# Mixing, routing and scattering as one batched stage in a graph layer with experts

**Trace summary.** How to read it: one execution, slowest core, us unless ns; L and a number is a source line. 1 busy time by engine, 2 the same in 40 slices (tenths; PEclk the granted TensorE clock), 3 DMA queues, 4 the chain that set the end, 5 groups by cost and what they waited for, 6 DMA issues and landing times. The chain is left out here.

```text
span 2468.9 us, 46972 instructions
## 1 busy us (share of the span) xinstructions
PE 2007.9 (81%) x12040; PEld 1691.6 (69%) x12040; DVE 1718.9 (70%) x4348; ACT 1029.5 (42%) x2164; POOL 1349.0 (55%) x1295
## 2 busy tenths in 40 slices
PE   5999678998988999989897860008999999999996
PEld 4888556666666666666665750008999999999995
DVE  4888577777777777777776983115667767767764
ACT  3555233333333333333332441205555555555553
POOL 1333267777777777777771225723445445445444
PEclk8999868888888888798887775558999999999998
DMA  6222366666666676766763544226676766776775
GB/s 193 89 89 90 109 173 194 194 193 189 195 194 195 193 195 187 200 194 190 196 194 107 142 145 140 103 85 181 183 190 173 189 185 173 186 194 171 184 193 143
DMA packets 249311, 414.21 MB, mean 168 GB/s; under 512 B 48166, under 2 KB 171116, under 8 KB 249156
## 3 DMA queue, kind: packets, MB, share of 16 engines
q1 hardware_dynamic: 184900, 257.78, 33.9%
q0 software_dynamic: 64384, 156.14, 25.8%
HBM read 342.42 MB, written 73.02 MB: 168 GB/s over the span
## 5 line engine op out<-in xcount | busy, mean ns | idle before, releaser
L612 POOL DMA_INDIRECT edge_G<-node_table,edge_idx x784 | 748.9, 955 | 245.5 <-issue 235.5
L887 PE MATMUL edge_O<-edge_G,edge_oh 128*128 128x264 f32 x1568 | 475.4, 466 | 0.0
L1586 POOL TENSOR_TENSOR ffn_w_low<-ffn_w_whole,ffn_w_high 114x1536 fp32r<-114x1536 f32 x55 | 192.6, 3503 | 418.0 <-ACT ffn_w_high L1753 418.0
L887 PEld LDWEIGHTS edge_O<-edge_G,edge_oh 128*128 128x128 f32 x1568 | 356.2, 234 | 75.6 <-issue 0.5
L851 PE MATMUL edge_R<-edge_erw,edge_oht 128*128 128x32 f32 x1582 | 223.1, 298 | 91.0 <-ACT edge_oht L785 90.8
L851 PEld LDWEIGHTS edge_R<-edge_erw,edge_oht 128*128 128x128 f32 x1582 | 215.4, 217 | 112.7 <-issue 87.2
L812 ACT ACTIVATE edge_W<-edge_q 128x56 f32<-128x56 f32 x112 | 24.8, 221 | 612.6 <-DVE edge_q L717 612.6
L1753 ACT ACTIVATE ffn_w_high<-ffn_w_whole 128x1368 fp32r<-128x1368 f32 x165 | 228.9, 1387 | 75.4 <-DMA ffn_w_whole<-in_w2T 73.5
L1698 DVE TENSOR_TENSOR ffn_h_low<-ffn_h,ffn_h_high 114x512 fp32r<-114x512 f32 x162 | 190.1, 1173 | 76.1 <-ACT ffn_h_high L1778 76.1
L732 DVE TENSOR_TENSOR edge_G<-edge_G,edge_W 128x1792 f32<-128x1792 f32 x112 | 225.5, 2014 | 0.2 <-ACT edge_W L812 0.2
L1601 POOL DMA_INDIRECT out_x<-ffn_y,ffn_tags x108 | 182.3, 1688 | 24.9 <-issue 23.2
(11 more groups left out here) (297 smaller groups left out, 5798.9 us busy)
## 6 DMA issues: line engine op xcount, KB each, us to landing
edge_dstb<-in_dst_cols SPq DMA_DIRECT2D x114, 448.0 KB
ffn_w_whole<-in_w1T SPq DMA_DIRECT2D x56, 684.0 KB, 8.6
ffn_w_whole<-in_w3T SPq DMA_DIRECT2D x56, 684.0 KB, 6.7
ffn_w_whole<-in_w2T SPq DMA_DIRECT2D x56, 684.0 KB
aggregate<-edge_osum SPq DMA_DIRECT2D x112, 132.0 KB, 2.5
ffn_xr<-rows_by_expert SPq DMA_DIRECT2D x56, 258.0 KB, 7.1
edge_G<-node_table,edge_idx POOLq DMA_INDIRECT x784
node_table<-proj_proj POOLq DMA_DIRECT2D x50, 144.0 KB, 2.1
```

What stands on the lines that cost most here:

```text
L612: pool.indirect_dma_start(G[:, b, t, :], None, table, bass.IndirectOffsetOnAxis(idx[:, half, b, t:t + 1], 0)).then_inc(gathered[b], 16)
L887: pe.matmul(pO[c][:, 0:AGG], oh[:, c, t, :], G[:, b, t, 0:AGG], start=(t == 0), stop=False)
L1586: pool.tensor_tensor(w_low[2][:, b, :, :], w_whole[2][:, :, :], w_high[2][:, b, :, :].bitcast(F32), ALU.subtract).then_inc(w_low_ok[2], 1)
```

**Starting point.**

| what | from the profile |
|---|---|
| time of the profiled execution / its span | 2470.79 us / 2468.9 us |
| busy share: TensorE, VectorE, ScalarE, GpSimd | 81%, 70%, 42%, 55% |
| first stage, about | 0 to 280 us, granted clock 0.98 |
| edges, about | 280 to 1318 us |
| mixing, about | 1330 to 1473 us, granted clock 0.74 |
| routing, about | 1474 to 1499 us |
| scatters issued | 1499.8 to 1628 us |
| experts, about | 1638 us to the end |

**Reference program.**

```python
xn = _layernorm(x, axis=-1)
x = x + _L0_gnn_ref(xn, ..., src, dst) + _L0_mix_ref(xn[None], w_qkv, w_out, b_out)[0]
x = x + _L0_ffn_ref(_layernorm(x, axis=-1)[None], router_w, w1, w2, w3)[0]
# graph: rst = segment_sum(feat_src[src] * softmax over the edges of a node, dst)
# mix:   out = q @ (k^T v) / N;  out @ w_out.T + b_out   (k, v normalised per head)
# experts:
logits = flat @ router_w.T
probs = jax.nn.softmax(logits, axis=-1)
topk_probs, topk_idx = jax.lax.top_k(probs, TOP_K)
topk_probs = topk_probs / (jnp.sum(topk_probs, axis=-1, keepdims=True) + 1e-09)
out = jnp.einsum('ne,nec->nc', gates, y)     # y: silu(x w1) * (x w3) through w2
```

**Modification.** The bias is now added to x on GpSimd in the first stage, and the sum goes to DRAM; mixing reads it from there. Mixing, routing and scattering become one function, unrolled over the 50 tiles, with three buffers for the loads. After tiles 17, 31, 43 and 49 a batch of tiles (16, 14, 12, 8) is routed, and GpSimd scatters that batch while later tiles are mixed. Ranks within an expert are carried from batch to batch by a scan along the tiles. ScalarE writes the normalised rows straight into the rows to be scattered. The first part of the output is written from SyncE's queue, batch by batch, in place of at the start of routing.

```diff
+    xb_d = nc.dram_tensor("x_with_bias", [NP, DIM], F32).ap()
...
+        bias, xb = sb("bias", [P, DIM]), sb("xb", [P, 2, DIM])
+        bias_in = sem("bias_in")
+        biased, xb_stored = sems("biased"), sems("xb_stored")
...
         def _(sp):
             def load(i, b):
                 sp.wait_ge(xn_ok[b], i)
+                sp.wait_ge(biased[b], i)
                 hold(sp)
                 sp.dma_start(xt[:, b, :], x[ds((2 * i + b) * P, P), :]).then_inc(x_in[b], 16)
...
+            sp.dma_start(bias[:, :], b_out.to_broadcast([P, DIM])).then_inc(bias_in, 16)
...
         @block.gpsimd
         def _(pool):
+            pool.wait_ge(bias_in, 16)
             @turns(pool, TURNS)
             def _(i):
                 for b in range(2):
                     t = 2 * i + b
+                    pool.wait_ge(x_in[b], 16 * i + 16)
+                    pool.wait_ge(xb_stored[b], 16 * i)
+                    pool.tensor_tensor(xb[:, b, :], xt[:, b, :], bias[:, :], ALU.add).then_inc(biased[b], 1)
+                    pool.wait_ge(biased[b], i + 1)
+                    hold(pool)
+                    pool.dma_start(xb_d[ds(t * P, P), :], xb[:, b, :]).then_inc(xb_stored[b], 16)
                     pool.wait_ge(xT_ok[b], i + 1)
                     pool.dma_start(xnT_d[ds(t, 1), :, :].rearrange("o p n -> (o p) n"),
                                    xT[:, b, :, :].rearrange("p k n -> p (k n)")).then_inc(xT_stored[b], 16)
...
                     pool.dma_start(table[ds(t * P, P), :], proj[:, b, 0:ROW]).then_inc(proj_stored[b], 16)
                     pool.dma_start(er_table[ds(t * P, P), :], proj[:, b, ROW:WID]).then_inc(proj_stored[b], 16)
             for b in range(2):
+                pool.wait_ge(xb_stored[b], 16 * TURNS)
...
-            combine(nc, x, xnT_d, agg_d, mix, b_out, router, ident, eps_col, x2, xn, logits)
-            route(nc, xn, x2, logits, sent_d, counts, out)
+        combine_and_route(nc, xb_d, xnT_d, agg_d, mix, router, ident, eps_col, sent_d, counts, out)
...
+def combine_and_route(nc, xb_d, xnT_d, agg_d, mix, router, ident, eps_col, sent_d, counts, out):
...
+    E, B = EXPERTS, 3
+    BATCHES = ((0, 16), (16, 30), (30, 42), (42, NT))
...
+        def batch_due(t):
+            for k, (t0, t1) in enumerate(BATCHES):
+                if min(t1 + 1, NT - 1) == t:
+                    return k
+            return None
...
+            def load(t):
+                b = t % B
+                if t >= B:
+                    sp.wait_ge(xa_ok, t - B + 1)
+                    sp.wait_ge(mixed, t - B + 1)
+                sp.dma_start(ag[:, b, :], agg_d[t * P:t * P + P, :]).then_inc(tile_in[b], 16)
+                sp.dma_start(xT[:, b, :], xnT_d[t:t + 1, :, :].rearrange("o p n -> (o p) n")).then_inc(tile_in[b], 16)
+                sp.dma_start(xb[:, b, :], xb_d[t * P:t * P + P, :]).then_inc(tile_in[b], 16)
+            begun = 0
+            def begin_output(t0, t1):
+                nonlocal begun
+                whole = min(t1, NODES // P)
+                sp.wait_ge(x2_ok, t1)
+                sp.dma_start(out[t0 * P:whole * P, :].rearrange("(w p) d -> p w d", p=P), x2[:, t0:whole, :]).then_inc(out_begun, 16)
+                begun += 1
+                if whole < t1:
+                    sp.dma_start(out[whole * P:NODES, :], x2[0:NODES - whole * P, whole, :]).then_inc(out_begun, 16)
+                    begun += 1
+            sp.dma_start(rw[:, :, :], router.rearrange("(k p) e -> p k e", p=P)).then_inc(rw_in, 16)
+            for t in range(NT):
+                load(t)
+                for t0, t1 in BATCHES:
+                    if t == t1 + B:
+                        begin_output(t0, t1)
+            begin_output(*BATCHES[-1])
...
+            for k, (t0, t1) in enumerate(BATCHES):
+                pool.wait_ge(slots_ok, 3 * k + 3)
+                pool.wait_ge(copied, 2 * t1)
+                hold(pool)
+                for t in range(t0, t1):
+                    for c in range(2):
+                        pool.indirect_dma_start(sent_d, bass.IndirectOffsetOnAxis(slot_i[:, t, c:c + 1], 0), rows[:, t, c, :], None,
+                                                bounds_check=E * CAP - 1, oob_is_err=False).then_inc(sent, 16)
+            pool.wait_ge(sent, 32 * NT)
...
+            def weight_sums(t):
+                dve.wait_ge(tile_in[t % B], 48 * (t // B) + 48)
+                dve.tensor_scalar(den[:, t % B, :], ag[:, t % B, DIM:AGG], 1e-30, None, ALU.max).then_inc(den_ok, 1)
+            def inverse_sums(t):
+                dve.wait_ge(den_ok, t + 1)
+                dve.reciprocal(rden[:, t % B, :], den[:, t % B, :]).then_inc(rden_ok, 1)
+            def graph_part(t):
+                b = t % B
+                dve.wait_ge(rden_ok, t + 1)
+                dve.tensor_tensor(gr[:, b, :].rearrange("p (h d) -> p h d", h=GHEADS), ag[:, b, 0:DIM].rearrange("p (h d) -> p h d", h=GHEADS),
+                                  rden[:, b, :].rearrange("p (h o) -> p h o", o=1).to_broadcast([P, GHEADS, GDIM]), ALU.mult).then_inc(gr_ok, 1)
+            def add_graph_part(t):
+                dve.wait_ge(gr_ok, t + 1)
+                dve.tensor_tensor(xa[:, t % B, :], gr[:, t % B, :], xb[:, t % B, :], ALU.add).then_inc(xa_ok, 1)
...
+            def route(k):
+                t0, t1 = BATCHES[k]
+                w = t1 - t0
+                lg, valid_k = logits[:, t0:t1, :], valid[:, t0:t1]
+                prob_k, work_k, equal_k, index_k = (a[:, 0:w, :] for a in (prob, work, equal, index))
+                dve.wait_ge(lg_ok, t1)
+                then(dve.tensor_reduce(most[:, 0:w], lg, AX.X, ALU.max))
+                dve.tensor_tensor(work_k, lg, over_experts(most, w), ALU.subtract).then_inc(exponents_in, 1)
+                if k:
+                    before = BATCHES[k - 1]
+                    then(dve.tensor_copy(taken[k][:, :, 0:1], so_far[k - 1][:, :, before[1] - before[0]:]))
+                dve.wait_ge(exponents, k + 1)
...
+                then(dve.tensor_tensor(taken[k][:, :, 1:].rearrange("p e t -> p t e"), equal_k,
+                                       valid_k.rearrange("p (t o) -> p t o", o=1).to_broadcast([P, w, E]), ALU.mult))
+                dve.tensor_tensor_scan(so_far[k][:, :, :].rearrange("p e t -> p (e t)"), resets[k][:, :, :].rearrange("p e t -> p (e t)"),
+                                       taken[k][:, :, :].rearrange("p e t -> p (e t)"), 0.0, ALU.mult, ALU.add).then_inc(chosen_ok, 1)
...
+                dve.wait_ge(ranked, k + 1)
+                then(dve.tensor_tensor(index_k, p_rank[:, 0:w * E].rearrange("p (e t) -> p t e", e=E), over_nodes(region[:, :], w), ALU.add))
+                for c in range(2):
+                    then(dve.tensor_tensor(equal_k, chosen[:, c, 0:w, :], index_k, ALU.mult))
+                    then(dve.tensor_reduce(slot[:, 0:w, c], equal_k, AX.X, ALU.add))
+                dve.tensor_tensor(slot_i[:, t0:t1, :], slot[:, 0:w, :], past_all[:, t0:t1].rearrange("p (t o) -> p t o", o=1)
+                                  .to_broadcast([P, w, 2]), ALU.add).then_inc(slots_ok, 1)
...
+            weight_sums(0)
+            inverse_sums(0)
+            graph_part(0)
+            add_graph_part(0)
+            for t in range(NT):
+                b, more = t % 2, t + 1 < NT
+                dve.wait_ge(xa_ok, t + 1)
+                dve.wait_ge(mixed, t + 1)
+                dve.tensor_tensor(x2[:, t, :], xa[:, t % B, :], pm[b][:, 0:DIM], ALU.add).then_inc(x2_ok, 1)
+                if more:
+                    weight_sums(t + 1)
+                dve.wait_ge(x2_ok, t + 1)
+                dve.bn_stats(stats[:, b, :], x2[:, t, :]).then_inc(stats_ok, 1)
+                if more:
+                    inverse_sums(t + 1)
+                dve.wait_ge(stats_ok, t + 1)
+                dve.wait_ge(shift_ok, max(t - 1, 0))
+                dve.bn_aggr(mv[:, b, :], stats[:, b, :]).then_inc(mv_ok, 1)
+                if more:
+                    graph_part(t + 1)
+                dve.wait_ge(sd_ok, t + 1)
+                dve.wait_ge(copied, max(2 * t - 2, 0))
+                dve.reciprocal(rs[:, b:b + 1], sd[:, b:b + 1]).then_inc(rs_ok, 1)
+                if more:
+                    add_graph_part(t + 1)
+                dve.wait_ge(rs_ok, t + 1)
+                dve.scalar_tensor_tensor(shift[:, b:b + 1], mv[:, b, 0:1], -1.0, rs[:, b:b + 1], ALU.mult, ALU.mult).then_inc(shift_ok, 1)
+                k = batch_due(t)
+                if k is not None:
+                    route(k)
+            dve.wait_ge(counted_all, 1)
+            dve.tensor_tensor(counts[:, :], p_total[:, 0:E], region[:, :], ALU.add)
...
+            def keep_logits(t):
+                act.wait_ge(routed, t + 1)
+                act.activation(logits[:, t, :], pl[t % 2][:, 0:E], ACT.Copy).then_inc(lg_ok, 1)
+            def normalise(t, c):
+                b = t % 2
```

(192 more changed lines are left out.)

100 lines of the change are left out of this document (25 added, 75 removed).

**Forecast.** The prediction took a one-iteration loop through GpSimd's bias add and the reload to bound the first stage. Its sum was 2471 - 96 (merged stage) + 147 (loop 137, clock 10) = 2522 us; forecast 2520, 8 chances in 10 for 2480 to 2570.

**Outcome.** Slower: a run takes 3.4% more time than it did.

The changed kernel takes 2552.88 us (median of 4 runs, 2550.27 to 2558.15) and the kernel before 2471.26 us on the same chip: the ratio is 1.034, with a 95% interval of 1.0307 to 1.0372. The profiled executions, 2468.9 and 2548.8 us, differ by 79.9 us.

| stretch | before | after | difference |
|---|---|---|---|
| first stage: first to last bn_stats on its tiles | 258.5 us | 386.4 us | +127.9 us |
| from there to mixing's first product on VectorE (edges, barriers) | 1065.3 us | 1068.2 us | +2.9 us |
| mixing, routing, scattering: that product to the first instruction of the experts | 309.2 us | 264.8 us | -44.4 us |
| experts, to the end of the span | 830.5 us | 824.0 us | -6.5 us |

What follows compares the result with a forecast made beforehand.

Steps and rivals of the forecast that it cites:

- The loop in the first stage: First stage: copy, table stores, bias add, reload and bn_stats take 7.5 us per iteration, 2.85 above the period, 137 us over 48 tiles.
- 10 us for a lower clock in that stage: First stage: 10 us added for a lower granted clock with TensorE idling.
- The gain of the merged stage: Mixing, routing and scattering: batches overlap scatters with later tiles, 210 us in place of 306, 96 us less.
- after 18 tiles at 2.86 us: Mixing: first scatters start after 18 tiles at 2.86 us and a short routing, about 61 us in.
- The first routing, estimated at 10 us: Merged stage: a short routing of 10 us ahead of the first scatters.
- The way to the other side: Landing nearer 1.5 us, loop 113 us, clock free, scatters gapless, 185 for 306: near 2463 us; within 0.5%: 0.06, faster: 0.10.

**Why the prediction was right, and where its terms were off.**

The forecast was 2520 us, in a range of 2480 to 2570 that holds the 2552.88 us measured, and the side, slower, was right. The main cause of the outcome is the order of GpSimd's work in the first stage, which cost 128 us, nearly three times what the merged stage gained.

- **The loop in the first stage.** The prediction said that the bias add, put behind the table stores of the tile before and ahead of the reload of x, closes a loop over the projection copy, the stores, the add, the reload and bn_stats, of 7.5 us in place of 4.66. The trace shows a period of 7.55 us, and by term: copy to the end of the stores 2.27 us (2.3 forecast), add, issue and landing 3.06 (2.98), bn_stats to the next copy 2.22 (2.2). From its first bn_stats to its last the stage took 128 us more (137 forecast). Part of the difference lies in the old period: in the trace of the kernel before, 4.66 us takes turns with 4.88, as from 205.58 to 210.46, and the sum took the shorter of the two; with their mean, 4.77, its loop gives 131. With the changed first stage alone the kernel took 135 us more than before; with the add moved one place earlier in GpSimd's order, and no work removed, 117 of the 128 us came back and the whole change became 1.0% faster than the kernel before.
- **10 us for a lower clock in that stage.** The prediction added them because TensorE would idle there. Nothing of it was seen. The granted clock was 0.92 there in place of 1.00, but the loop's own terms fill the 7.55 us, and none of them is TensorE's.
- **The gain of the merged stage.** This is the term that was mis-sized: mixing, routing and scattering were to take 96 us less, and took 44 less. The step that failed was to carry the old 2.86 us per tile into the new stage ("after 18 tiles at 2.86 us"). The change took normalising from VectorE to ScalarE and put it behind the copy of the previous tile's logits, so TensorE waited for ScalarE and ScalarE for TensorE, and a tile took 3.81 us. With these two ScalarE instructions swapped the period fell to 3.05 us and 32 us came back. The first routing, estimated at 10 us, took about 13.5, from 1527.7 to 1541.3, and mixing stood still meanwhile. In it VectorE waited 4.16 us for the exponential, which on ScalarE stands behind the rest of the tile's work and a table load of 1.28 us; the load back for the square root, 1.28 us as well, ran beside VectorE's work. So the first scatter came after 82 us where 61 were forecast, and the scatters, which were to run on for about 150 us, took 172, since their queue was dry for 43.7 us. With the swap the three parts still took 232.6 us where 210 were forecast; how the rest divides between the longer routings and TensorE's lower clock (0.50 in place of 0.74), which then sets the 3.05 us, was not tested.
- **The rest.** Lower gain and lower loss together: -44 in place of -96, +128 in place of +147, with +3 and -6 us in stages that the change doesn't touch, is +80 us in the traces, where 51 was summed. The two errors partly cancel: the forecast loss with the gain that came would have given 2574 us, above the range. To that extent the range holds by luck.
- **The way to the other side.** The prediction's strongest case for no loss needed a landing of 1.5 us, no cost of the clock, and scatters fed without a gap. The clock cost nothing, but the landing was about 2 us after the issue, and the scatters did starve.

The Trainium skill's page "ScalarE activation tables: per-element evaluation and per-set limits", in "What a function is on this engine", gives 1283 ns for a table load; the trace agrees, with 1.28 us for each of the two loads in that routing.

**What to carry to other kernels.**

Before work is given to an engine that seems half idle, follow where in that engine's order it comes and what now waits for it: GpSimd was busy for three tenths of the first stage in the kernel before (82.58 of 280 us), yet an add of 0.75 us cost 128, since a buffer's reload waited for it and it waited for the end of the iteration before. Add up such a loop around one iteration and compare it with the period; the sum from rows of the old trace came within 0.1 us. And when an operation moves to another engine, price the period anew from that engine's order, since the old period belonged to the old order.

**What the runs showed of the hardware.**

With the bias add of the first stage moved one place earlier in GpSimd's order, it runs in about half of the tiles at the time at which VectorE multiplies two arrays of 128x8. That product took 0.78 us beside an add of 0.75 us (200.06 to 200.84, against 200.05 to 200.80), and over the 50 tiles 24.8 us in place of 6.7, or 18 more, where the stage stays 11 us longer than before. In 200 us of that stage TensorE waited 6.5 us for what comes behind the product. In the full change the add falls into VectorE's wait for the reload, and the same product has a median of 134 ns. The Trainium skill's page "SBUF — State Buffer", in "SBUF: two separate sides", has VectorE and GpSimd share a pair of ports under an exclusive lock, which a VectorE operation with two inputs in SBUF needs when GpSimd reads SBUF; the trace agrees, with the 0.78 us beside 0.75. That the lock is the cause of the long product, and the product of the 11 us, was not tested by itself.
